# Linear attention and mixture of experts: high and low activations-by-keys in one 256-wide product, expert loop with written-out ends, result rows finished in the last units

### What does this kernel compute?

```
xn  = layernorm(x)
# linear attention, 32 heads of 64, no softmax
q, k, v = relu(xn @ Wq), relu(xn @ Wk), xn @ Wv
kv  = einsum('bhsd,bhse->bhde', k, v)
out = einsum('bhsd,bhde->bhse', q, kv) / clip(einsum('bhsd,bhd->bhs', q, k.sum(s)), 1e-6)
A   = out @ Wo + bo
# feed-forward block: causal attention (16 heads on 4 key heads, rotary), then experts
r   = xn + causal_attention(rmsnorm(xn, ln1)) @ wo
n2  = rmsnorm(r, ln2)
cw  = normalised weights of the top 4 of 32 experts by softmax(n2 @ gate.T) + bias
F   = r + sum_e cw[e] * (silu(n2 @ weg[e]) * (n2 @ weu[e])) @ wed[e] + shared expert(n2)
result = x + A + F
```

### What does the change do?

In each pair of heads the `kv` product takes high and low `xk`, which now lie side by side, as one operand of 256 columns with the high part of Wv, and 128 columns of high `xk` with the low part: four matmuls for six. The two results are added afterwards (`kv_side`, `kv_sum`), and then rounded and split. `kv` takes two banks. The expert loop has a written-out head and tail, where only the tiles that exist are worked on, and its buffers are no longer cleared. The clearing of the semaphores is moved ahead of the first half, and the barrier of all engines that stood there goes. The routing's slots move by about one, the first gathers and their sums move within unit 8. `finish` is gone: batches 0 to 2 are transposed, added and stored in the last two units and at the end of the block, and batch 3's sums stay in SBUF for the last addition.

```diff
-            (0, "C"): [("r2", 0), ("r2", 1)],
-            (0, "D"): [("lt", 0)],
-            (0, "E"): [("lt", 1), ("lg", 0), ("row", 0)],
-            (0, "F"): [("lg", 1), ("row", 1), ("r2", 2), ("r2", 3)],
-            (1, "A"): [("lt", 2)],
-            (1, "B"): [("lt", 3), ("lg", 2), ("row", 2)],
-            (1, "C"): [("lg", 3), ("row", 3)],
+            (0, "D"): [("r2", 0), ("r2", 1)],
+            (0, "E"): [("lt", 0)],
+            (0, "F"): [("lt", 1), ("lg", 0), ("row", 0)],
+            (1, "A"): [("lg", 1), ("row", 1), ("r2", 2), ("r2", 3)],
+            (1, "B"): [("lt", 2)],
+            (1, "C"): [("lt", 3), ("lg", 2), ("row", 2)],
+            (1, "D"): [("lg", 3), ("row", 3)],
...
+        return [("fy", u - UNITS + 2)] if slot == "B" and u >= UNITS - 2 else []
...
+    def matmuls(self, pe, kind, b):
+        nc, k = self.nc, self.kernel
+
+        def transposed(i, c):
+            for j in range(2):
+                at = (TB * b + 2 * i + j) * P
+                last = nc.tensor.transpose(self.tile("fy", b, i)[:, j * QD + c * P:j * QD + (c + 1) * P], k.accT[:, c, at:at + P], k.ident[:, :])
+            return last
+
+        if b < B - 1:
+            pe.wait_ge(self.lin.o_added, C * (UNITS - B + b + 1))
+            for i in range(2):
+                self.banks.claim(pe, ("fy", b, i))
+                for c in range(C):
+                    last = transposed(i, c)
+                last.then_inc(self.fin_ps, 1)
+        else:
+            for c in range(C):
+                pe.wait_ge(self.lin.o_added, C * (UNITS - 1) + c + 1)
+                self.banks.claim(pe, ("fy", b, c))
+                for t in range(TB):
+                    at = (TB * b + t) * P
+                    last = nc.tensor.transpose(self.tile("fy", b, c)[:, t * P:(t + 1) * P], k.accT[:, c, at:at + P], k.ident[:, :])
+                last.then_inc(self.fin_ps, 1)
+
+    def add_rows(self, dve, b):
+        v = self.nc.vector
+        if b < B - 1:
+            dve.wait_ge(self.fin_in, 16 * (b + 1))
+            for i in range(2):
+                dve.wait_ge(self.fin_ps, 2 * b + i + 1)
+                at = self.result[:, 2 * i:2 * i + 2, :]
+                v.tensor_tensor(at, at, self.tile("fy", b, i).rearrange("p (t d) -> p t d", d=QD), ALU.add).then_inc(self.fin_done, 1)
+        else:
+            dve.wait_ge(self.used, self.PER * NT)
+            for c in range(C):
+                dve.wait_ge(self.fin_ps, 2 * b + c + 1)
+                at = self.last[:, :, c * P:(c + 1) * P]
+                v.tensor_tensor(at, at, self.tile("fy", b, c).rearrange("p (t d) -> p t d", d=P), ALU.add).then_inc(self.fin_done, 1)
...
+        sums_back(0)
+        rows(12)
+        rows(13)
+        store(0)
+        sums_back(1)
+        rows(14)
+        rows(15)
+        store(1)
+        sums_back(2)
+        store(2)
+        sp.wait_ge(self.fin_done, 2 * B)
+        sp.dma_start(out_rows[:, self.LATE:self.LATE + 2, :], self.last[:, 0:2, :]).then_inc(self.fin_last, 16)
...
+        if u == UNITS // 2 and t < TB - 1:
+            return
+        n = 8 * (u - UNITS // 2) + self.AHEAD
+        for i in (n + 2 * t, n + 2 * t + 1) if u > UNITS // 2 else range(n, n + 8):
...
+        if slot == "C" and u >= UNITS - 2:
+            self.add_rows(dve, u - UNITS + 2)
         n = 8 * (u - UNITS // 2)
-        for i in {"C": range(n, n + 2), "D": range(n + 2, n + 4), "E": range(n + 4, n + 6), "F": range(n + 6, n + 8)}.get(slot, ()):
+        adds = {"C": range(n, n + 2), "D": range(n + 2, n + 4), "E": range(n + 4, n + 6), "F": range(n + 6, n + 8)}
+        if u == UNITS // 2:
+            adds = {"E": range(n, n + 4), "F": range(n + 4, n + 8)}
...
-                nc.clear_and_free_semaphores(nc.allocated_since(before))
-                nc.all_engine_barrier()
                 with ExitStack() as mem:
                     self.sparse_experts(mem)
                 with ExitStack() as mem:
                     self.linear_attention(1, mem)
-            with ExitStack() as mem:
-                self.finish(mem)
...
-        xk = [sb(mem, name(f"xk_{s}"), [P, C, GRP], F32R) for s in ("hi", "lo")]
+        xk_both = sb(mem, name("xk"), [P, C, PAIRS, 2, P], F32R)
+        xk = [xk_both[:, :, :, i, :] for i in range(2)]
...
-        END = [("kv", stop - 1), ("qt", stop - 1), ("m", stop - 1), ("o", stop - 1)]
-        parts = {"k": TB, "qt": PAIRS, "m": 2, "xk": C, "o": C} | side.parts
+        END = [("kv", stop - 1)] + [("fy", 2)] * half + [("qt", stop - 1), ("m", stop - 1), ("o", stop - 1)] + [("fy", 3)] * half
+        parts = {"k": TB, "kv": 2, "qt": PAIRS, "m": 2, "xk": C, "o": C} | side.parts
...
+        if half == 0:
+            nc.clear_and_free_semaphores(self.spent)
...
-                    wait(act, sig.kv_ps, 1, u, 1)
+                    wait(act, sig.norm_done, 4 * TB, u, 4 * TB)
+                    for a in range(2):
+                        wait(act, sig.kv_ps, 2, u, a + 1)
+                        kvp = tile("kv", u, a).rearrange("p (j i n) -> p j i n", j=2, i=2)
+                        nc.scalar.activation(kv_side[0:64, 2 * a:2 * a + 2], kvp[0:64, :, 1, 0:64], ACT.Copy)
+                        nc.scalar.activation(kv_side[64:P, 2 * a:2 * a + 2], kvp[64:P, :, 1, 64:P], ACT.Copy).then_inc(sig.kv_side, 1)
+
+                def round_kv(u):
+                    wait(act, sig.kv_sum, 2, u, 2)
                     if u == first:
                         act.wait_ge(sig.zeroed, 2 * (half + 1))
-                    kvp = tile("kv", u).rearrange("p (j n) -> p j n", j=PAIRS)
-                    nc.scalar.activation(kv[0][0:64, :, 0:64], kvp[0:64, :, 0:64], ACT.Copy)
-                    nc.scalar.activation(kv[0][64:P, :, 64:P], kvp[64:P, :, 64:P], ACT.Copy).then_inc(sig.kv_hi, 1)
+                    nc.scalar.activation(kv[0][0:64, :, 0:64], kv_sum[0:64], ACT.Copy)
+                    nc.scalar.activation(kv[0][64:P, :, 64:P], kv_sum[64:P], ACT.Copy).then_inc(sig.kv_hi, 1)
...
+                        if t == 0 and u > first:
+                            round_kv(u - 1)
...
+                    wait(dve, sig.norm_done, 4 * TB, u, 4 * TB)
+                    for a in range(2):
+                        wait(dve, sig.kv_side, 2, u, a + 1)
+                        kvp = tile("kv", u, a).rearrange("p (j i n) -> p j i n", j=2, i=2)
+                        nc.vector.tensor_tensor(kv_sum[0:64, 2 * a:2 * a + 2], kvp[0:64, :, 0, 0:64], kv_side[0:64, 2 * a:2 * a + 2], ALU.add)
+                        nc.vector.tensor_tensor(kv_sum[64:P, 2 * a:2 * a + 2], kvp[64:P, :, 0, 64:P], kv_side[64:P, 2 * a:2 * a + 2], ALU.add).then_inc(sig.kv_sum, 1)
+
+                def low_kv(u):
                     wait(dve, sig.kv_hi, 1, u, 1)
-                    kvp = tile("kv", u).rearrange("p (j n) -> p j n", j=PAIRS)
-                    nc.vector.tensor_tensor(kv[1][0:64, :, 0:64], kvp[0:64, :, 0:64], kv[0][0:64, :, 0:64].bitcast(F32), ALU.subtract)
-                    nc.vector.tensor_tensor(kv[1][64:P, :, 64:P], kvp[64:P, :, 64:P], kv[0][64:P, :, 64:P].bitcast(F32), ALU.subtract).then_inc(sig.kv_lo, 1)
+                    nc.vector.tensor_tensor(kv[1][0:64, :, 0:64], kv_sum[0:64], kv[0][0:64, :, 0:64].bitcast(F32), ALU.subtract)
+                    nc.vector.tensor_tensor(kv[1][64:P, :, 64:P], kv_sum[64:P], kv[0][64:P, :, 64:P].bitcast(F32), ALU.subtract).then_inc(sig.kv_lo, 1)
...
+                        if t == 0 and u > first:
+                            low_kv(u - 1)
...
+                low_kv(stop - 1)
+                if half == 1:
+                    side.add_rows(dve, 2)
                 finish_q(stop - 1)
                 finish_m(stop - 1)
                 add_out(stop - 1)
+                if half == 1:
+                    side.add_rows(dve, 3)
...
-                    banks.claim(pe, ("kv", u, 0))
                     for j in range(PAIRS):
-                        js = slice(j * P, (j + 1) * P)
-                        for c in range(C):
-                            last = mm3(nc, tile("kv", u)[:, js], wpair("v", c, j * P, (j + 1) * P), [x[:, c, js] for x in xk], c == 0, c == C - 1)
-                    last.then_inc(sig.kv_ps, 1)
+                        if j % 2 == 0:
+                            banks.claim(pe, ("kv", u, j // 2))
+                        out = tile("kv", u, j // 2)[:, j % 2 * 2 * P:(j % 2 + 1) * 2 * P]
+                        (v_hi, v_lo), (b_hi, b_lo) = (wpair("v", c, j * P, (j + 1) * P) for c in range(C))
+                        nc.tensor.matmul(out, v_hi, xk_both[:, 0, j, :, :].rearrange("p i n -> p (i n)"), start=True, stop=False)
+                        nc.tensor.matmul(out[:, 0:P], v_lo, xk_both[:, 0, j, 0, :], start=False, stop=False)
+                        nc.tensor.matmul(out[:, 0:P], b_lo, xk_both[:, 1, j, 0, :], start=False, stop=False)
+                        last = nc.tensor.matmul(out, b_hi, xk_both[:, 1, j, :, :].rearrange("p i n -> p (i n)"), start=False, stop=True)
```

(115 more changed lines are left out.)

295 lines of the change are left out of this document (137 added, 158 removed).

### Where does the old version spend its time?

The page is one execution under the profiler, slowest core; times in us unless marked ns, Lnnn a source line. Parts: engine busy times, 40 slices in busy tenths (PEclk is TensorE's granted clock), DMA queues, the critical chain, the costliest instruction groups (busy, mean ns, idle before and its releaser), DMA issues. The chain is left out here.

```text
span 1383.1 us, 25335 instructions
## 1 busy us (share of the span) xinstructions
PE 1270.9 (92%) x7593; PEld 1112.0 (80%) x7593; DVE 1099.3 (79%) x2320; ACT 808.4 (58%) x1898; POOL 654.1 (47%) x730
## 2 busy tenths in 40 slices
PE   2999999999999999976999999879999978999995
PEld 2888888888888788864688888769999967888884
DVE  6888888887888888855577988758888858889885
ACT  3877777777777777743544434257777743344331
POOL 2555555554555555533111576545555534443340
PEclk8999999999999999998999999989999999999998
DMA  5000000000000197604200354379999963223123
GB/s 188 28 17 1 1 21 17 1 1 22 17 1 1 79 417 226 196 10 133 76 16 11 127 161 147 112 234 347 343 337 343 336 219 99 66 78 95 54 61 130
DMA packets 109545, 164.83 MB, mean 119 GB/s; under 512 B 12000, under 2 KB 65664, under 8 KB 109440
## 3 DMA queue, kind: packets, MB, share of 16 engines
q1 hardware_dynamic: 100992, 144.66, 31.0%
q0 software_dynamic: 6144, 16.79, 3.7%
q10 hardware_dynamic: 2304, 2.10, 0.4%
HBM read 107.92 MB, written 68.55 MB: 128 GB/s over the span
## 5 line engine op out<-in xcount | busy, mean ns | idle before, releaser
L1435 POOL TENSOR_TENSOR gqa_prob<-gqa_prob,gqa_rinv 128x128 f32<-128x128 f32 (+3 forms) x260 | 215.7, 860 | 207.5 <-DVE gqa_rinv L1610 207.5
L964 POOL TENSOR_TENSOR lin_q<-lin_q,lin_rn 128x512 f32<-128x512 f32 x64 | 68.6, 1072 | 230.3 <-DVE lin_rn L1072 229.5
L1488 ACT ACTIVATE gqa_prob<-ps,gqa_nmax 128x128 f32<-128x128 f32 (+3 forms) x260 | 133.8, 528 | 47.8 <-DVE gqa_nmax L1582 47.8
L1428 POOL TENSOR_TENSOR gqa_t<-gqa_swap,sinr 128x512 f32<-128x512 f32 x80 | 103.8, 1301 | 45.5 <-ACT gqa_swap L1474 44.4
L1582 DVE CUSTOM_DVE_ANT_0 ps<-ps,mask 128x128 f32<-128x128 f32 (+3 forms) x260 | 119.4, 519 | 7.1 <-PE ps L114 6.8
L112 PE MATMUL ps<-lin_w_hi,xT_hi 128*128 128x512 f32 x256 | 102.3, 399 | 8.9 <-PEq L1796 6.4
L1620 DVE TENSOR_TENSOR gqa_pT_lo<-ps,gqa_pT_hi 128x512 fp32r<-128x512 f32 (+1 forms) x198 | 106.0, 586 | 0.2 <-ACT gqa_pT_hi L1498 0.2
L1845 POOL TENSOR_TENSOR ex_wd_lo<-ex_fetched,ex_wd_hi 128x256 fp32r<-128x256 f32 x76 | 56.2, 739 | 98.6 <-ACT ex_wd_hi L1867 98.6
L114 PE MATMUL ps<-lin_w_hi,xT_lo 128*128 128x512 f32 x256 | 100.7, 393 | 0.0
L113 PE MATMUL ps<-lin_w_lo,xT_hi 128*128 128x512 f32 x256 | 100.6, 393 | 0.0
L112 PE MATMUL ps<-ex_x_hi,ex_wgu_hi 128*128 128x256 f32 x304 | 93.1, 306 | 5.0 <-DVE ex_x_lo L1887 4.9
(11 more groups left out here) (287 smaller groups left out, 4325.0 us busy)
## 6 DMA issues: line engine op xcount, KB each, us to landing
ex_fetched<-expert_weights SPq DMA_DIRECT2D x79, 384.0 KB, 5.3
ex_rows<-expert_rows SPq DMA_DIRECT2D x80, 256.0 KB, 5.2
expert_out<-ex_y SPq DMA_DIRECT2D x76, 256.0 KB, 5.2
expert_rows<-cos_sin SPq DMA_DIRECT2D x36, 512.0 KB, 6.1
rt_area<-expert_rows SPq DMA_DIRECT2D x64, 128.0 KB, 2.1
expert_weights<-in_weg SPq DMA_DIRECT2D x32, 128.0 KB, 2.6
expert_weights<-in_weu SPq DMA_DIRECT2D x32, 128.0 KB, 2.7
expert_weights<-in_wed SPq DMA_DIRECT2D x32, 128.0 KB, 2.8
```

The source lines that it names most:

```text
L964: nc.gpsimd.tensor_tensor(at, at, rn[:, t, :].unsqueeze(2).to_broadcast([P, GH, LIN_D]), ALU.mult).then_inc(sig.qn_done, 1)
L1428: nc.gpsimd.tensor_tensor(t2[:, r % 2, :], swap[:, r % 2, :], sinr[:, batch * S:(batch + 1) * S], ALU.mult).then_inc(t2_done.sem, 1)
L1435: last = nc.gpsimd.tensor_tensor(at, at, rinv[:, n % 2, i:i + 1].to_broadcast([P, (i + 1) * P]), ALU.mult)
L1488: nc.scalar.activation(prob[:, n % 2, off[i]:off[i + 1]], score(n, i), ACT.Exp, bias=nmax[:, n % 2, i:i + 1], scale=-1.0, accum_out=rsum[: ...
```

### What were the times without the change?

| what | value |
|---|---|
| median of three runs | 1378.14 us |
| the profiled execution | 1384.94 us, span 1383.1 us |
| TensorE busy, over the span | 1270.9 us (92%) |
| VectorE, ScalarE, GpSimd busy | 1099.3, 808.4, 654.1 us |
| 1183 to 1213 us (second half): TensorE, VectorE, ScalarE | 29.95, 25.59, 11.03 us of 30 |
| 780 to 810 us (first half): TensorE, VectorE | 29.91, 28.50 us of 30 |
| last operation of the first half ends, first of the experts starts | 898.4, 905.2 us |
| first matmul of the experts | 909.1 us |
| last matmul of the experts, first of the second half | 1115.6, 1122.3 us |
| last addition to `accT` starts | 1366.2 us |

### What was predicted before the run?

The prediction took TensorE to bound the kernel where the change acts. Its terms, 13 - 3 + 12 + 3 + 9 + 10 = 44 us, less a little for new VectorE collisions, gave 1338 us, range 1324 to 1353.

### Faster or slower?

Change in run time: -1.6%.

The kernel after took 1356.48 us, the median of four runs (1355.16 to 1357.42), against 1378.17 us before (four runs, 1374.88 to 1383.50). The ratio is 0.9838, with an interval of 0.9806 to 0.9871. That is 22 us less, where 40 were forecast. The profiled execution took 1356.15 us.

The account below looks back on a forecast made before the run.

Parts of the forecast that it names:

- the wide product: Linear-attention units: fewer matmuls save 0.8 us in each of 16 units, 13 us; longer chains at the halves' ends cost 3.
- the bad case: Linear-attention units: VectorE, over 90% busy in some, becomes the pacer, losing 2 us a unit; 1384 us; slower 0.02.
- The two waits: TensorE's waits at the starts of the halves, 7.9 us (reciprocal root) and 4.6 us (GpSimd): 9 of 12.5 us saved.
- The expert loop: Expert stage: five useless steps go, 13.5 us, fill and drain give about 3 back; with fewer transfers, no clearing, 12 saved.
- The barrier: Between the first half and the experts, in a gap of over 7 us: dropping it should give 3 us.
- The finish: After the linear attention's last addition: three quarters of result rows finished earlier, some 6 us left of 16, 10 saved.
- The strongest way to the other side: VectorE becomes the pacer, losing 2 us a unit, and removed expert steps were hidden behind transfers: 1384 us; slower 0.02.

### Why was the prediction wrong?

It forecast 1338 us (1324 to 1353) and a gain of 40 us; 22 us were gained, 1356.48 us. The direction was right, the time outside the range. Of the 18 us that are missing, 15 lie in the wide product, which was to give 10 us on balance and took 5; the moved slots gave less than counted too.

**What made the kernel faster.** The main cause is the written-out expert loop: alone in the kernel before it took 1365.1 us for 1380.3, by the ratio of the paired runs 13.7 us less. Dropping the barrier behind the first half took 2.4 us more (1362.7), which is not clear of the noise. Finishing the result rows in the last units, with the moved routing slots and first gathers, took another 11.0 us (1351.6), 9.4 by the ratios. The wide product then gave 4.8 us back (1356.5), 4.0 by the ratios. Each step starts from the time of the one before it, so these runs lead from 1365.1 to the measured 1356.5 us; only the start, 1378 to 1380 us, differs by the runs it was taken beside.

**The wide product: the step that failed.** High and low activations-by-keys in one product of 256 columns, four matmuls for six, were counted as 13 us gained against 3 us of longer chains of copy, sum, high, low at the ends of the two halves. The matmuls did become cheaper as said, 1.8 us a unit for 2.63. But alone in the kernel before the product made it slower, 1383.1 us for 1378.6 (ratio 1.0031, 1.0014 to 1.0048), and taking it out of the kernel after made that faster, 1351.6 us for 1356.5. The copy and the sum alone cost 10.6 us: without them, the matmuls unchanged and the low activations-by-keys left out of the result, the kernel took 1345.9 us. Two things were missed.

- The price was read as four small operations that fit in VectorE's free time, with 3 us at the ends. What counted at an open end is the number of times the work passes between ScalarE and VectorE, each of which takes its turn in a queue: high, low became copy, sum, high, low. Inside the halves the added work itself, 1.1 us of sums a unit on VectorE, and these turns in the queue act together, and no run separates them. Most of the price fell inside the halves. With the product alone, the fourteen distances from one unit's product to the next add up to 415.7 us for 415.9 before, where 11 us less were expected: the whole gain was eaten there. In the kernel after, leaving out copy and sum made these distances 9.8 us shorter. Of the two ends, only the second half's stood in the open. There TensorE's wait for the low part of `kv` was 3.4 us with the product alone and 0.4 us without it, and the stretch from the last product to the last `o` took 18.2 us for 14.5. At the end of the first half the same wait grew from 1.0 to 4.0 us and cost nothing, since the experts' start follows GpSimd's last scatter of their rows: from the last product to the experts' first matmul were 27.8 us with the product alone and 28.1 before.
- The gain of 0.8 us was taken for all 16 units, as TensorE is busy 29.9 of 30 us. It came in full only in quiet units (27.6 for 28.5 us with copy and sum left out). Where VectorE has little room left the cheaper matmuls gave nothing, and the whole of them was worth 5.7 us, not 13. In the kernel before VectorE was busy 90 to 95% of the time from the product of unit 1 to that of unit 2, from 3 to 4, from 11 to 12 and from 12 to 13. With the product alone these four took 120.3 us for 116.4, and the other ten 4.1 us less than before. That VectorE was busy 28.50 of 30 us in one such stretch stood in the table before; it was used only for the bad case, and not to strike those units off the sum.

**The two waits: a gain that was not kept.** TensorE waited 7.9 us for the routing's reciprocal root at the start of the first half and 4.6 us for GpSimd at the start of the second, and 9 of these 12.5 us were counted as saved by other slots. The 7.9 us wait for the reciprocal root did go, and the first product started 9.9 us earlier than with the slots put back. But with the slots put back the kernel took 1356.7 us for 1356.5: nothing. The routing's work on VectorE was not less, only pushed into later units: from the product of unit 1 to that of unit 2, and from 3 to 4, it took 3 us longer each, with VectorE busy 89% and 95% of the time and TensorE 92% and 88%. The 4.6 us wait for GpSimd behind its gathers went too, but a wait of 5.0 us for the new sum took its place: the sums over the gathered rows, now bunched at the end of unit 8, stand ahead of it in VectorE's queue, and one waits 1.5 us for its gather. The time from the product of unit 8 to that of unit 9 is 36.5 us for 35.5, and 34.5 with the product undone, where TensorE still waits 4.2 us at this place.

**The expert loop: right in size.** 12 us were counted for five idle steps and the clearing, and the new loop alone gave 13.7. The loop is 195 us long for 207, and the second half starts 3 us sooner behind it. The experts did not start sooner for want of the clearing: they wait for the scattered rows.

**The barrier: a small gain, its size open.** 3 us were counted. The medians show 2.4 us, not clear of the noise, and the traces 1 us between GpSimd's last scatter and the experts' first matmul (12.7 us for 13.8).

**The finish: right in size, as far as the runs can tell.** 10 us were counted for finishing three quarters of the result rows earlier; no run has this alone. The last addition now stands 5.5 us ahead of the end, not 16.9. Units 13 to 15 pay for it: with the product undone they took 29.4 us for 28.5 and the last stretch 17.3 us for 14.5, 4.5 us in all, as the transposes and adds go there. The 11.0 us by the medians are more than 11.4 - 4.5 = 6.9. The rest lies in the expert loop, which is 190 to 191 us in the kernels with the folded finish and 194 to 195 us in those without, at the same code: TensorE waits 2.3 and 3.7 us for `ex_x_lo` in the latter and 0.2 to 0.9 us in the former. Why is open, so this part of the gain was not foreseen; it is not the barrier, as the loop stayed at 194.1 us without it.

**The strongest way to the other side** was VectorE as the pacer, losing 2 us in every unit, with nothing gained in the expert loop. VectorE as the pacer was the right mechanism, but only in some units of either half: it ate the gain of the product and of the slots, and the loop's gain stayed.

### What carries over to other kernels?

Saving time on the busiest engine pays only in the stretches where the second engine has room for it; take the busy time of the second engine unit by unit, and strike off the units in which it is above nine tenths. In a full unit, price an added step at no less than its own duration on the engine that is short of room. At an open end, price it by how often the work goes to another engine and what stands in that engine's queue, not by its own duration: two more handovers, with operations of 0.3 to 0.4 us, cost 3 us where nothing else was ready (3.4 us of waiting for 0.4). Before paying for a longer stretch, ask what starts the next one: the same 3 us cost nothing where the experts waited for GpSimd's scatters anyway. An earlier start gained by moving work is kept only if the engine that does the work has room in the place where it goes.

### What did the runs show of the hardware?

A wait can cost twice, as the granted clock can fall behind it. After the wait of 4.02 us at the end of the first half, the kernel after shows:

```profile
882.39 0.58 PE L112 MATMUL ps<-lin_w_hi,lin_kv_hi 128*128 128x256 f32 x1 [4.02 <-DVE lin_kv_lo L1184]
882.77 0.41 PE L113 MATMUL ps<-lin_w_lo,lin_kv_hi 128*128 128x256 f32 x1
882.98 0.41 PE L114 MATMUL ps<-lin_w_hi,lin_kv_lo 128*128 128x256 f32 x1
```

The granted clock from 882.4 to 886.7 us is 0.50 (1.2 GHz), and matmuls of 256 columns start 0.21 us apart. In the kernel before with the expert loop alone, which had waited 1.02 us there, the clock stayed at 1.00 (2.4 GHz) and they start 0.12 us apart. The twelve matmuls of `m` took 2.9 us for 1.7. The Trainium skill, "TensorE: Matmul & The Clock Gate", Part 1, has the same two rates, half the clock after idleness; this trace agrees. The clock also differs between kernels with the same work: behind a wait of 2.03 us for `lin_m_lo` at this end, the last 24 matmuls took 7.3 us at a mean granted clock of 0.77 in the kernel before, and 5.8 us at 1.00 with the expert loop alone, whose first half is the same. Why is not shown; such 1.5 us can fall on either side of a comparison of two traces.

GpSimd can hold up VectorE. In the kernel before, in unit 8:

```profile
1146.00 0.17 DVE L1068 TENSOR_SCALAR lin_norm<-lin_norm 128x8 f32<-128x8 f32 x1
...
1147.96 1.12 DVE L1068 TENSOR_SCALAR lin_norm<-lin_norm 128x8 f32<-128x8 f32 x1
1147.98 1.06 POOL L964 TENSOR_TENSOR lin_q<-lin_q,lin_rn 128x512 f32<-128x512 f32 x1
```

The same operation, on eight elements in each partition, takes 0.17 us in the first row and 1.12 us when it overlaps a product of GpSimd, and ends within 0.04 us of it; GpSimd's product takes 1.04 to 1.06 us in 31 of its 32 cases in the second half. The Trainium skill, "GPSIMD Engine Reference", Specifications, says that GpSimd's access to SBUF is shared with VectorE and that some of VectorE's instructions contend with it; these rows agree. So a busy VectorE is not always one at work. What this costs the units in which VectorE is short of room was not measured.

Of the four matmuls of a pair, the two of 128 columns start 0.06 and 0.11 us before their follower. In the kernel before, 24 of 128 columns in a row started 0.11 us apart but for the first, which had a follower after 0.06 us. So the order 256, 128, 128, 256 took 0.45 us for four.
